# Soft mixture of experts: exponentials of three batches turned in blocks and moved by DMAs

## The diff under test

- Host arrays of x and xT come in another token order: partition p = 32g + q, tile t holds token 128t + 4q + g.
- For batches 0 to 2 TensorE's turns of C and ScalarE's copies of them are gone. ScalarE writes the exponentials straight into CT, tokens on the partitions. In the experts' stage VectorE turns each tile within blocks of 32x32 (turn_blocks, twelve tiles, into memory of negL and zs), and 32 DMAs move the blocks back into CT with slots on the partitions. The tokens then lie in the second layout, partition p, tile t being token 4p + t.
- x1 of these batches is moved to that layout by 16 DMAs (into x_sb), and the scales scC by a small matmul and four copies (scM).
- The output products go in the order of batches 3, 0, 1, 2; batch 3 stays in the first layout, is turned by TensorE as before, and its store has four DMAs.
- Slot outputs of batches 0 and 1 go from VectorE to ScalarE; which engine takes which shift changes; banks and the order of the steps on TensorE, VectorE, ScalarE and GpSimd are written out anew. The gain GAIN1 moves from the weight to the statistics, and Wg from VectorE to ScalarE.

```diff
         sumC = sb("sumC", [P, B, NT])
         rC = sb("rC", [P, B, NT])
         scC = sb("scC", [P, B, NT])
+
+        scQ = sb("scQ", [P, NT, B - 1, P // 32])
+        scM = sb("scM", [P, B - 1, P // 32])
...
+
+        BL = 32
+        QP = P // BL
+        zs_mem = zs[:].rearrange("p b t d -> p (b t d)")[:, 0:NT * ES]
+        turn2 = negL[:].rearrange("p u t s -> p (u t s)").rearrange("p (k b t q) -> p k b t q", k=ES // BL, b=2, t=NT)
+        turn1 = zs_mem.rearrange("p (k t q) -> p k t q", k=ES // BL, t=NT)
+        turn = [turn2[:, :, 0, :, :], turn2[:, :, 1, :, :], turn1]
+
+        runs = [negL[:].rearrange("p u t s -> p (u t s)").rearrange("p (k r) -> p k r", k=ES // BL), zs_mem.rearrange("p (k r) -> p k r", k=ES // BL)]
+        CT_runs = [CT[:, 0:2, :, :].rearrange("p b j n -> p (b j n)").rearrange("p (j g r) -> p j g r", j=ET, g=QP),
+                   CT[:, 2, :, :].rearrange("p j n -> p (j n)").rearrange("p (j g r) -> p j g r", j=ET, g=QP)]
+        place = sn[:, 0:P]
+
         h = C[:].rearrange("p t q -> p (t q)").rearrange("p (u j q) -> p u j q", u=2, j=HT)
...
-        p_W = [pU, pT[0], pM, pU]
-
-        p_min = [pR, pR, pR, pU]
+        p_W = [pU, pT[0], pM, pT[0]]
+
+        p_min = [pT[1], pT[1], pT[1], pU]
+        p_slotsT = [pT[0], pR, pM]
         p_slots = [pM, pM, pM]
         p_slot3 = [pR, pR, pV]
...
-        V_THEN = (0, HALF, HALF, NT)
-        G_THEN = (0, HALF, HALF + NT, NT + NT)
+        ON_V = (HALF, 1, 1, NT)
+        V_THEN = (0, HALF, HALF + 1, HALF + 2)
+        G_THEN = (0, HALF, HALF + NT - 1, HALF + 2 * (NT - 1))
         W_RING = E // 2
+
+        Y_ORDER = (B - 1, 0, 1, 2)
 
         def by_pairs(ap):
...
+            for g in range(QP):
+                for t in range(NT):
+                    sp.dma_start(x_sb[t * BL:(t + 1) * BL, 0:B - 1, g * D:(g + 1) * D],
+                                 x1[g * BL:(g + 1) * BL, 0:B - 1, t * D:(t + 1) * D]).then_inc(ld_xM, 16)
+            for u in range(2):
+                sp.wait_ge(turned, NT * (2 + u))
+                for g in range(QP):
+                    for c in range(QP):
+                        sp.dma_start(CT_runs[u][c * BL:(c + 1) * BL, :, g, :], runs[u][g * BL:(g + 1) * BL, c::QP, :]).then_inc(ld_CT[u], 16)
+            sp.wait_ge(y_ready, 1)
+            for g in range(QP):
+                sp.dma_start(out[B - 1].rearrange("(t q g) d -> g q t d", t=NT, g=QP)[g],
+                             y_sb[g * BL:(g + 1) * BL, B - 1, :].rearrange("p (t d) -> p t d", d=D)).then_inc(st_y, 16)
+            for i, b in enumerate(Y_ORDER[1:-1]):
+                sp.wait_ge(y_ready, i + 2)
                 sp.dma_start(out[b].rearrange("(p t) d -> p (t d)", t=NT), y_sb[:, b, :]).then_inc(st_y, 16)
             for t0, t1 in ((0, HALF), (HALF, NT - 1), (NT - 1, NT)):
                 sp.wait_ge(y_tile_ready, t1)
-                sp.dma_start(out[B - 1].rearrange("(p t) d -> p (t d)", t=NT)[:, t0 * D:t1 * D],
-                             y_sb[:, B - 1, t0 * D:t1 * D]).then_inc(st_y, 16)
-            sp.wait_ge(st_y, 16 * (B + 2))
+                sp.dma_start(out[Y_ORDER[-1]].rearrange("(p t) d -> p (t d)", t=NT)[:, t0 * D:t1 * D],
+                             y_sb[:, Y_ORDER[-1], t0 * D:t1 * D]).then_inc(st_y, 16)
+            sp.wait_ge(st_y, 16 * (QP + B - 2 + 3))
 
 
         @block.gpsimd
...
-                    if b + 1 < B:
-                        scaled(b + 1)
+            for b in range(B - 1):
+                if b == 1:
+                    add_x(3)
+                scale2(b + 1)
                 if b == 0:
                     add_x(2)
-                if b < B - 1:
-                    shift(b, ON_V[b])
-                    if b == 1:
-                        add_x(3)
-                    for t in range(ON_V[b] + 1, NT):
-                        shift(b, t)
-                if b == 0:
-                    scaled(1)
+                for t in range(ON_V[b], NT):
+                    shift(b, t)
+                centred(b + 1)
+                scaled(b + 1)
             for e in range(E):
                 if e < W_RING:
...
@@ -503,9 +540,7 @@
 
             def exp_C(b, t):
                 act.wait_ge(negL_ready, NT * b + t + 1)
-                if b:
-                    act.wait_ge(trC_done, NT * (b - 1) + t + 1)
-                nc.scalar.activation(C[:, t, :], negL[:, b % 2, t, :], ACT.Exp, bias=nmC[:, b, t:t + 1], scale=-1.0,
+                nc.scalar.activation(C[:, t, :] if b == B - 1 else CT[:, b, t, :], negL[:, b % 2, t, :], ACT.Exp, bias=nmC[:, b, t:t + 1], scale=-1.0,
                                      accum_out=sumC[:, b, t:t + 1]).then_inc(expC_done, 1)
 
             def exp_D(b, t):
...
-                nc.scalar.activation(CT[:, b, :, t * P:(t + 1) * P], pT[t % 2][:].rearrange("p (j q) -> p j q", q=P), ACT.Copy).then_inc(CT_ready, 1)
+            def out_C(t):
+                act.wait_ge(trC_done, t + 1)
+                nc.scalar.activation(CT[:, B - 1, :, t * P:(t + 1) * P], pT[t % 2][:].rearrange("p (j q) -> p j q", q=P), ACT.Copy).then_inc(CT_ready, 1)
 
             def out_rows(b):
                 act.wait_ge(nmT_done, b + 1)
                 if b:
                     act.wait_ge(shifted, G_THEN[b])
-                else:
-
-                    act.wait_ge(shifted_v, HALF)
-                nc.scalar.activation(rows[:], pR[:], ACT.Copy).then_inc(rows_ready, 1)
+                nc.scalar.activation(rows[:], p_min[b][:], ACT.Copy).then_inc(rows_ready, 1)
+
+            def out_slots(b):
+                act.wait_ge(rD_ready, b + 1)
+                if b:
+                    act.wait_ge(slotsT_done, b)
+                for j in range(ET):
+                    src = p_slots[b][:, j * (D + 1):j * (D + 1) + D] if j < ET - 1 else p_slot3[b][:, 0:D]
+                    last = nc.scalar.activation(slots_sb[:, j, :], src, ACT.Copy, scale=rD[:, j:j + 1])
+                last.then_inc(slots_out, 1)
 
             def round_slotsT(b):
                 act.wait_ge(slotsT_done, b + 1)
-                nc.scalar.activation(slotsT_hi[:, :, b, :], pM[:].rearrange("p (e s) -> p e s", e=E), ACT.Copy, scale=ngs[:, 0:1]).then_inc(slotsT_hi_ready, 1)
+                nc.scalar.activation(slotsT_hi[:, :, b, :], p_slotsT[b][:].rearrange("p (e s) -> p e s", e=E), ACT.Copy, scale=ngs[:, 0:1]).then_inc(slotsT_hi_ready, 1)
 
             act.wait_ge(s_half, 1)
             nc.scalar.activation(gelu_try[:], half_neg[:, 0:1], ACT.Square).then_inc(s_table, 1)
+            act.wait_ge(ld["W"], 16)
+            act.wait_ge(ld["small"], 16)
+            nc.scalar.activation(Wg[:], W_sb[:], ACT.Copy, scale=cols[:, V_GRES:V_GRES + 1]).then_inc(s_Wg, 1)
+            nc.scalar.activation(tanh_g[:], cst[:, C_GATES:C_GATES + 2], ACT.Tanh).then_inc(s_tanh, 1)
             act.wait_ge(s_x0T, 1)
             nc.scalar.activation(xT[:, 0, :, :], pT[0][:].rearrange("p (t q) -> p t q", q=P), ACT.Copy).then_inc(s_xT0, 1)
-            act.wait_ge(ld["small"], 16)
-            nc.scalar.activation(tanh_g[:], cst[:, C_GATES:C_GATES + 2], ACT.Tanh).then_inc(s_tanh, 1)
             square_ctx(0)
...
                 if b:
-                    if b > 1:
-                        exp_D(b - 1, 1)
                     exp_C(b, 0)
+                if b == 1:
+                    exp_D(0, 0)
+                if b:
+                    exp_D(b - 1, 1)
+                exp_C(b, 1)
+                if b > 1:
+                    round_slotsT(b - 2)
                 if b:
                     exp_D(b - 1, 2)
-                exp_C(b, 1)
-                if b:
                     exp_D(b - 1, 3)
                 exp_C(b, 2)
+                if b == 1:
+                    scaled_product(3)
                 if b + 1 < B:
                     round_x1T(b + 1)
-                    out_C(b, 0)
                     exp_C(b, 3)
+                    if b == 0:
+                        scaled_product(2)
+                    out_rows(b)
                     if b:
-                        round_slotsT(b - 1)
-                    else:
-                        scaled_product(2)
-                    out_C(b, 1)
-                    out_rows(b)
-                    if b == 0:
-                        exp_D(0, 0)
-                        exp_D(0, 1)
-                    if b == 1:
-                        scaled_product(3)
-                    out_C(b, 2)
-                    out_C(b, 3)
-                    if b:
+                        out_slots(b - 1)
                         exp_D(b, 0)
             exp_C(B - 1, 3)
-            out_C(B - 1, 0)
-            out_C(B - 1, 1)
+            out_C(0)
+            out_C(1)
             opening_exp_D()
             for t in range(1, NT):
...
+            scaled_logits(0, 0)
+            scaled_logits(0, 1)
+            least_of_slots(0, 1)
+            scaled_logits(0, 2)
+            least_of_slots(0, 2)
+            residual1(1)
+            scaled_logits(0, 3)
+            token_stats2(1)
```

(314 more changed lines are left out.)

7 lines of the change are left out of this document (1 added, 6 removed).

## The computation

```python
x = x + tanh(g_xattn) * xattn(layernorm(x), ctx, lens, ...)       # x1 below
xn = rmsnorm(layernorm(x), norm_gamma); sn = rmsnorm(slot_embeds, ...)
logits = einsum('bnd,esd->bnes', xn, sn)
dispatch = softmax(logits, axis=1)                     # over the tokens
combine = softmax(logits.reshape(b, n, e * s), -1)     # over all slots
slots = einsum('bnd,bnes->besd', xn, dispatch)
h = gelu(einsum('besd,edh->besh', slots, w1) + b1)
eo = einsum('besh,ehd->besd', h, w2) + b2
x = x + tanh(g_ffn) * einsum('bmd,bnm->bnd', eo.reshape(b, e * s, D), combine)
```

## Where the time went without the edit

| | before |
|---|---|
| time, median of 3 runs | 107.74 us (107.48 to 107.75) |
| the profiled execution's own time | 107.68 us |
| its span in the profile | 105.8 us |
| TensorE busy | 100.6 us (95%) |
| VectorE busy | 69.7 us (66%) |
| ScalarE busy | 60.0 us (57%) |
| GpSimd busy | 52.4 us (49%) |
| chain that ended last: TensorE's share | 71% |
| granted TensorE clock, mean | 0.999 |

### Its profile

The page is one execution under the profiler, slowest core; times in us unless marked ns, Lnnn a source line. Parts: engine busy times, 40 slices in busy tenths (PEclk is TensorE's granted clock), DMA queues, the critical chain, the costliest instruction groups (busy, mean ns, idle before and its releaser), DMA issues.

```text
span 105.8 us, 2150 instructions
## 1 busy us (share of the span) xinstructions
PE 100.6 (95%) x761; PEld 89.7 (85%) x761; DVE 69.7 (66%) x179; ACT 60.0 (57%) x147; POOL 52.4 (49%) x68
## 2 busy tenths in 40 slices
PE   5999999899999999979999999999999999999991
PEld 2578655579999997958998999999999999999990
DVE  4599989899899687887989883834443115008251
ACT  3268659696978868698975957655533450000000
POOL 5189899999977399935999200044224000000000
PEclk9999999999999999999999999999999999999999
DMA  2799999993000000000000000000000000001332
GB/s 66 221 298 393 364 340 332 332 332 104 0 0 3 0 6 0 0 0 0 6 0 0 0 0 0 6 0 0 0 3 6 0 0 0 0 6 52 146 130 69
DMA packets 8788, 8.51 MB, mean 80 GB/s; under 512 B 786, under 2 KB 6346, under 8 KB 8778
## 3 DMA queue, kind: packets, MB, share of 16 engines
q1 hardware_dynamic: 8599, 8.30, 24.5%
q10 hardware_dynamic: 179, 0.08, 0.3%
HBM read 7.33 MB, written 1.05 MB: 79 GB/s over the span
## 4 chain that ended last, share of the span: by engine, by line
PE 71%; POOL 14%; issue 4%; DMA 3%; DVE 3%; ACT 2%; SPq 1%; POOLq 0%; DVEq 0%
PE pM L1011 7%; PE pM L1205 7%; PE pL L1227 7%; PE pU L1205 7%; PE pL L964 6%; PE pL L1193 5%; PE pT L976 5%; POOL c L357 4%; PE pR L1227 3%; DMA cst<-in_small 3%; PE pV L1193 3%; POOL negL L395 2%; POOL x L370 2%; PE pR L1193 2%; PE pT L1242 2%
## 5 line engine op out<-in xcount | busy, mean ns | idle before, releaser
L405 POOL TENSOR_TENSOR w_lo<-w_sb,w_hi 128x512 fp32r<-128x512 f32 x8 | 10.2, 1274 | 16.8 <-DVE w_hi L870 12.8
L677 DVE TENSOR_SCALAR_CACHE_REDUCE negL<-pL,c 128x512 f32<-128x512 f32 x16 | 11.7, 747 | 2.3 <-PE pL L964 1.9
L395 POOL TENSOR_TENSOR negL<-rows,negL 128x512 f32<-128x512 f32 x8 | 10.1, 1280 | 5.1 <-ACT rows L536 5.1
L508 ACT ACTIVATE C<-negL,nmC 128x512 f32<-128x512 f32 x16 | 11.5, 720 | 0.5 <-DVE negL L677 0.5
L1011 PEld LDWEIGHTS pM<-zs,negL 128*128 128x128 f32 x72 | 9.4, 191 | 1.4 <-ACT negL L517 0.9
L1011 PE MATMUL pM<-zs,negL 128*128 128x129 f32 x72 | 10.3, 279 | 0.1
L517 ACT ACTIVATE negL<-negL 128x512 f32<-128x512 f32 x15 | 9.2, 633 | 1.5 <-POOL negL L395 1.3
L629 ACT ACTIVATE C<-pL,cst 128x256 f32<-128x256 f32 x16 | 6.8, 480 | 4.9 <-PE pL L1193 4.9
L527 ACT ACTIVATE CT<-pT 128x512 f32<-128x512 f32 x14 | 7.9, 602 | 1.9 <-PE pT L976 1.9
L976 PE MATMUL pT<-ident,C 128*128 128x128 f32 x64 | 8.6, 272 | 0.0
L357 POOL TENSOR_TENSOR c<-var,half_neg 128x4 f32<-128x4 f32 (+1 forms) x7 | 8.0, 1137 | 0.6
(11 more groups left out here) (216 smaller groups left out, 267.1 us busy)
## 6 DMA issues: line engine op xcount, KB each, us to landing
w_sb<-in_L_ffn_w SPq DMA_DIRECT2D x16, 256.0 KB, 6.4
x_sb<-in_x SPq DMA_DIRECT2D x4, 256.0 KB, 4.8
xT<-in_xT SPq DMA_DIRECT2D x3, 256.0 KB, 5.3
out_y<-x_sb SPq DMA_DIRECT2D x3, 256.0 KB, 2.0
b_sb<-in_L_ffn_b SPq DMA_DIRECT2D x1, 512.0 KB, 6.5
slot_raw<-in_L_ffn_slot_embeds SPq DMA_DIRECT2D x1, 256.0 KB, 3.8
CT<-in_ctx SPq DMA_DIRECT2D x1, 234.0 KB
out_y<-x_sb SPq DMA_DIRECT2D x1, 128.0 KB, 1.7
```

The source lines that it names most:

```text
L395: nc.gpsimd.tensor_tensor(negL[:, b % 2, t, :], rows[:], negL[:, b % 2, t, :], ALU.subtract).then_inc(shifted, 1)
L405: nc.gpsimd.tensor_tensor(w1_lo[:, e % W_RING, :], w1_sb[:, e, :], w1_hi[:, e % W_RING, :].bitcast(F32), ALU.subtract).then_inc(w_lo_ready, 1)
L508: nc.scalar.activation(C[:, t, :], negL[:, b % 2, t, :], ACT.Exp, bias=nmC[:, b, t:t + 1], scale=-1.0, accum_out=sumC[:, b, t:t + 1]).then ...
L677: nc.vector.tensor_scalar(negL[:, b % 2, t, :], pL[t % 2][:], c2[:, b, t:t + 1], None, ALU.mult, ALU.min, accum_out=nmC[:, b, t:t + 1]).th ...
```

## Measured

The kernel now needs 1.1% less time.

The changed kernel took 106.42 us (median of 4 runs, 106.06 to 106.83) beside 107.61 us for the kernel before (median of 4 runs): a ratio of 0.989, 95% interval 0.985 to 0.993. Measured again later it took 106.76 us beside 108.03 us (0.987, 0.983 to 0.992). The gain is real, 1.2 us, and a third of the 3.5 us that was forecast. One of the four executions of the last kernel of the experiments (two issuers and half the bytes) fell in a slower state, 106.96 us at a granted clock of 0.984, and is left out of its numbers.

The account below looks back on a forecast made before the run. TensorE was taken to set the time from about 20 us on; of 5.3 us of transposes 3.5 us were to come off, with the added turns and moves fitting in the expert layers, giving 104.2 us, range 102.3 to 107.2 us.

Parts of the forecast that it names:

- TensorE sets the pipeline: From about 20 us to the end TensorE sets the time; between 32 and 44 us it is busy 11.88 of 12 us.
- two thirds of 5.3 us: Pipeline: twelve tiles' transposes, 0.44 us of chain each, are 5.3 us; about two thirds was expected off, 3.5 us.
- The reason that was given first for the missing third: Pipeline: VectorE is nearly as full, some eight tenths of each us filled; logits' banks come free only through its 0.75 us passes.
- The other reason: Pipeline: latency from least logits to slots stays, and some filler that covered it is gone; no size given.
- the turns on VectorE fit beside the experts: Expert layers: twelve block turns at 0.75 us, 9 us more, fit where VectorE is busy 12.72 of 30 us.
- the moves of two batches take about 6 us at the loads' rate and the third has more slack: Expert layers: 2 MB leave near 74.5 us at 330 to 390 GB/s, five experts' layers ahead; third batch's 1 MB has more slack.
- The way named to a slower kernel: Moves inside SBUF at a third of the loads' rate: 27 us, last product some 5 us late, end near 109 us; slower 0.13.
- the tail stays as long: End of the kernel: the order of outputs leaves the tail as long as before.

## Afterwards

### Why the prediction was right in direction and wrong in size

**The main cause.** The change, which takes twelve tiles' transposes off TensorE, made the stage ahead of the experts 3.48 us shorter (the last batch's slot products start at 54.78 us instead of 58.26 us). The DMAs that took their place gave back 2.1 us: one engine issued 32 moves one after the other, most of them 0.64 us apart, from 75.5 to 97.0 us. The last landed at 98.5 us, 1.6 us after TensorE was free for the product that reads it, and the output products took 12.81 us instead of 10.72 us. Without the moves the kernel took 104.50 us, ratio 0.972 to the kernel before; with them 106.42 us, ratio 0.989.

**That TensorE sets the pipeline, and that two thirds of 5.3 us come off: right.** Forecast were 3.5 us, and 3.48 us came off there; two thirds was a guess, so that it came so close is luck. From the first logits of the second batch, at 22.4 us in both kernels, to the last batch's slot products TensorE was busy 4.70 us less and idle 1.16 us more. The same change moved slot outputs from VectorE to ScalarE and wrote the order of the steps anew, and no run took the transposes off alone, so how much of the 3.48 us is theirs isn't shown. The reason that was given first for the missing third finds little support. VectorE's fullness was to take it back, but with 2.8 us of VectorE's work taken out of the pipeline (and the third batch's moves issued by ScalarE) the slot products started at 54.33 us, only 0.2 to 0.65 us earlier than in six profiles, of the changed kernel and its variants, with that work in place. The other reason, that work went which had filled waits, fits better, though no run tests it: the transposes stood at the turn from one batch to the next, and TensorE waits there. Waits of TensorE's weight loads ahead of the last slot products, before and then after (what waited, for what: us in total, times, longest):

```profile
PEld pR L994 <- DVE nmD L693: 1.4, 2, 1.0
PEld pM L1011 <- ACT negL L517: 0.9, 2, 0.6
PEld pL L964 <- DVE x1T_lo L667: 0.2, 1, 0.2
```

```profile
PEld pT L1074 <- DVE nmD L731: 1.7, 3, 1.0
PEld pL L1041 <- DVE x1T_lo L705: 1.3, 3, 0.8
PEld pV L1015 <- DVE onehot L692: 0.6, 1, 0.6
PEld pR L1126 <- ACT slots_sb L576: 0.5, 1, 0.5
...
```

All waits listed there sum to 2.5 us before and to 5.2 us after. Those for exponentials (negL) stay about as they were (0.9 and 0.8 us in all). The others rise: for the minima over tokens (nmD), for the rest of the turned x1 (x1T_lo), for the one-hot rows and for ScalarE's slot outputs. No run isolated each, so their shares stay open.

**That the turns on VectorE fit beside the experts: right for TensorE, wrong for the moves.** They were put at 0.75 us each and took 0.69 us in the mean; TensorE stayed full, and slot products with experts became only 0.23 us longer. But the 12.72 of 30 us that VectorE was busy there before is an average over the stage. After the change VectorE was busy 16.62 of the 17 us from 63 to 80 us. The moves were to leave once the third expert's output was in, which TensorE ended at 71.1 us; they left at 75.5 us, when VectorE had made the turns they wait for. By an estimate from these times, moves issued 4.4 us earlier at the same pace would have landed at about 94.1 us, ahead of the 97.0 us at which TensorE wanted the last of them. No run started them earlier.

**That the moves of two batches take about 6 us at the loads' rate and the third has more slack: the step that failed.** It priced the moves by bytes alone and left out what each issue costs. Sixteen moves of 128 KB took 11.15 us to issue and the sixteen of 64 KB behind them on the same engine 10.27 us, so the third batch, which was to have more slack, was the one that TensorE waited 1.62 us for. With half the bytes in each they took 10.84 and 10.20 us, and TensorE still waited 1.25 us for the last. With the third batch's moves issued by ScalarE that wait was gone. The number of moves was in the diff, and an issue's cost was in the trace before, where SyncE's loads stood about 0.47 us apart at the start, which alone makes 15 us of 32 moves:

```profile
4.50 0.43 SPq L326 DMA_DIRECT2D x_sb<-in_x  x1
4.97 0.43 SPq L327 DMA_DIRECT2D xT<-in_xT  x1
```

The price by bytes was too low as well: the DMA engines were 0.93 busy at 207 GB/s from 80 to 84 us, and at that rate the 2 MB of two batches take 10 us and not 6 (an estimate). The same bytes in fewer moves were not tried.

**The way named to a slower kernel came nearer to what happened, by another mechanism and smaller.** It had 3 MB at a third of the loads' rate, 27 us, a wait of some 5 us and 109 us in the end. The issues took 21.5 us and the waits cost 2.1 us, less than the gain ahead of them. Its wait of some 5 us comes out only with the start of the moves by the old times, 74.5 us, and their reader by the new ones (99.7 us less the 3.5 us forecast). That the moves did start about then, at 75.5 us, is luck: VectorE's turns held them up.

**That the tail stays as long: right.** From the start of the last output product to the end of the span it took 6.1 us before and 6.2 us after.

**Bytes come second.** With the third batch's moves issued by ScalarE the kernel took only 105.88 us. The wait of the last product was gone, but the first group landed 1.3 us too late for the second product, its last move 3.3 us after its issue began. With two issuers and half the bytes no wait was left, and it took 104.75 us (ratio 0.970), the level without moves. So one issuer's pace, from its late start on, sets the end of the moves in the changed kernel, and with two issuers the bytes are the next limit. The DMA engines' share from 80 to 84 us was 0.92 with two issuers, 0.93 in the changed kernel and 0.49 with two issuers and half the bytes, so it shows the load of the bytes and not the second issuer. The Trainium skill, "DMA: Bandwidth & Descriptors", section "Issuing engines are not separate DMA queues", says that DMAs of all issuers run on the same DMA engines, and that issuing from several engines saves only the time of initiating, which is usually small beside the DMA itself. The runs with two issuers agree with the first. As for the second, one issue of 0.64 us is less than the 2.1 to 2.6 us (medians) in which a move landed, but 32 issues in a row took 21.5 us, and here that time was worth saving.

### What to carry to other kernels

Price a group of DMAs twice, by bytes and by count times the interval between issues in the trace, and let the larger set when the last one lands; then hold that against the start of its first reader. Count from when the engine that makes their input will really be done, by its queue of work in that stretch and not by its mean load. Work taken off the busiest engine may give back less than its busy time, for it may have been the filler of that engine's waits (here 4.70 us less work and 1.16 us more idle time). When a gain doesn't arrive at the end, a table of the starts of a few landmarks on the busiest engine, before and after, tells in which stage it was lost.

### What the runs showed of the hardware

- A move within SBUF took SyncE 0.60 us to issue plus 0.04 us, whatever its size from 32 to 128 KB, where most of the first loads of 256 KB from HBM took 0.43 us plus 0.04 us. In the changed kernel one issue of the moves took 1.48 us, and one of the sixteen moves of x1, 48 KB each, 1.44 us; what held these up is open.
- Moves within SBUF filled the DMA engines at a lower rate than the loads. In the changed kernel they were 0.93 busy at 207 GB/s from 80 to 84 us, with pieces of 1 KB, where the loads before, from 8 to 20 us, had 354 GB/s at a share of 1.07 as the profile counts it. The Trainium skill, "DMA: Bandwidth & Descriptors", section "Why small descriptors are slow (HBM only)", has it that SBUF to SBUF doesn't suffer from small pieces. The two sizes of this trace agree: the third batch's pieces of 512 bytes moved 99 GB/s at a share of 0.41 from 89 to 95 us, no less for the same share. Why both are slower than the loads was not tried.

```profile
80.00:84.00 4.00, 4.00 (x38) 4.00 (x37) 1.09 (x3) 1.67 (x5) 0.00 (x0) 1.00 0.93 207
89.00:95.00 6.00, 6.00 (x56) 6.00 (x55) 2.16 (x8) 0.00 (x0) 0.00 (x0) 1.00 0.41 99
```

- The block turn of a 128x512 tile on VectorE took 0.69 us, about as long as its other passes over such a tile (0.75 us for the scaled logits).
